# TensorE's order within a step of a pipelined attention and feed-forward kernel: values behind the scores, both probability transposes last

## The diff under test

On TensorE the values product of pair t-1 moves from behind the feed-forward product to directly behind the scores. The transposes of the second sample's probabilities of pair t move from behind the next step's scores to the end of step t, and the skip product moves ahead of both sets of transposes. On VectorE the copy of the second sample's turned probabilities moves from between the two maxima to ahead of both. Nothing is added or left out. `result` keeps its place ahead of `residual` in VectorE's order.

```diff
--- before.py
+++ after.py
@@ -329,17 +314,17 @@
                 mm.then_inc(x1_turned, 1)
 
             def rest_of_step(t, par, with_ffn=True):
+                values(t - 1, 1 - par)
                 if with_ffn:
                     ffn(t - 3, 1 - par)
-                values(t - 1, 1 - par)
                 turn_x1(t - 2)
                 kv(t + 1, 1 - par)
+                skip(t, par)
                 turn_probs(t, 0, par)
-                skip(t, par)
+                turn_probs(t, 1, par)
 
             def step(t, par):
                 pair_scores(t, par)
-                turn_probs(t - 1, 1, 1 - par)
                 rest_of_step(t, par)
 
 
@@ -373,8 +358,8 @@
             values(0, 0)
             turn_probs(1, 0, 1)
             skip(1, 1)
+            turn_probs(1, 1, 1)
             scores(2, 0, 0)
-            turn_probs(1, 1, 1)
             scores(2, 1, 0)
             rest_of_step(2, 0, with_ffn=False)
             pe.wait_ge(signs_ready, 1)
@@ -387,7 +372,6 @@
 
 
             scores(LAST - 1, 0, 0)
-            turn_probs(LAST - 2, 1, 1)
             scores(LAST - 1, 1, 0)
             values(LAST - 2, 1)
             turn_x1(LAST - 3)
@@ -571,8 +555,8 @@
                 nc.vector.tensor_copy(probs_t[:, par, 1, :], ps_probs_t[1][:, :]).then_inc(probs_t1_ready, 1)
 
             def step(t, par, with_result=True):
+                copy_probs(t - 1, 1 - par)
                 maxima(t, 0)
-                copy_probs(t - 1, 1 - par)
                 maxima(t, 1)
                 invert(t, 0)
                 if with_result:
@@ -630,8 +614,8 @@
                     step(t + odd, (1 + odd) % 2)
             step(LAST - 2, 1)
 
+            copy_probs(LAST - 2, 1)
             maxima(LAST - 1, 0)
-            copy_probs(LAST - 2, 1)
             maxima(LAST - 1, 1)
             invert(LAST - 1, 0)
             residual(LAST - 2, 2)
```

## The program it belongs to

```python
def xattn(pcd_up, pcd_down, Wq, Wk, Wv, Wskip):
    q = einsum('oc,bcn->bon', Wq, pcd_up)
    k = einsum('oc,bcm->bom', Wk, pcd_down)
    v = einsum('oc,bcm->bom', Wv, pcd_down)
    energy = einsum('bcn,bcm->bnm', q, k) / sqrt(C)      # C = 64
    attention = softmax(energy, axis=-1)
    return einsum('oc,bcn->bon', Wskip, pcd_up) + einsum('bnm,bcm->bcn', attention, v)

def ffn(x, kernel, scale):
    return scale * einsum('bsi,if->bsf', x, kernel * 2.0 - 1.0)

x = x + tanh(g_xattn[0]) * xattn(layernorm(x), ctx_1024, Wq, Wk, Wv, Wskip)
x = x + tanh(g_ffn[0]) * ffn(layernorm(x), L0_ffn_kernel, L0_ffn_scale)
```

## The kernel as it stood

| | before |
|---|---|
| time, median of 3 runs | 130.93 us (130.71 to 135.44) |
| span of the profiled execution | 128.7 us |
| PE (TensorE) busy | 122.7 us, 95% |
| DVE (VectorE) busy | 97.5 us, 76% |
| ACT (ScalarE) busy | 81.6 us, 63% |
| POOL (GpSimd) busy | 65.6 us, 51% |
| chain that ended last, PE's share | 89% |
| granted TensorE clock | 1.000 |

### Profiler output for the unedited kernel

How to read it: one execution, slowest core, us unless ns; L and a number is a source line. 1 busy time by engine, 2 the same in 40 slices (tenths; PEclk the granted TensorE clock), 3 DMA queues, 4 the chain that set the end, 5 groups by cost and what they waited for, 6 DMA issues and landing times.

```text
span 128.7 us, 2830 instructions
## 1 busy us (share of the span) xinstructions
PE 122.7 (95%) x768; PEld 74.6 (58%) x768; DVE 97.5 (76%) x243; ACT 81.6 (63%) x323; POOL 65.6 (51%) x98
## 2 busy tenths in 40 slices
PE   5899889999999999999999999999999999999991
PEld 5687565664756656565656564747374767643460
DVE  1458275778989898898979897989798976765972
ACT  3117694696869594949494949596877769641210
POOL 6327546455556565655455555564636455552400
PEclk9999999999999999999999999999999999999999
DMA  3460513003020605050505041413231200020044
GB/s 86 107 202 3 148 57 106 3 20 84 20 82 20 170 9 175 0 183 0 183 1 182 1 139 45 118 65 111 72 140 43 87 0 0 0 82 8 6 159 163
DMA packets 8138, 9.91 MB, mean 77 GB/s; under 512 B 1345, under 2 KB 4161, under 8 KB 8129
## 3 DMA queue, kind: packets, MB, share of 16 engines
q1 hardware_dynamic: 8032, 9.80, 24.0%
q0 software_dynamic: 96, 0.00, 0.1%
HBM read 5.60 MB, written 4.19 MB: 76 GB/s over the span
## 4 chain that ended last, share of the span: by engine, by line
PE 89%; DVE 5%; DMA 2%; issue 1%; SPq 1%; DVEq 0%
PE ps_ffn L298 17%; PE ps_attn L289 13%; PE ps_probs_t L320 12%; PE ps_attn L314 11%; PE ps_scores L280 9%; PE ps_scores L267 9%; PE ps_turned L328 6%; DMA wq_sb<-in_L_xattn_Wq 2%; PE ps_kv L237 2%; PE ps_kv L236 2%; PE ps_scores L298 1%; PE ps_ffn L253 1%; DVE x L527 1%; DVE x_all L669 1%; PE ps_kv L298 1%
## 5 line engine op out<-in xcount | busy, mean ns | idle before, releaser
L438 ACT ACTIVATE probs<-ps_scores,minus_max 128x128 f32<-128x128 f32 x128 | 45.1, 377 | 25.2 <-DVE minus_max L514 25.2
L701 POOL TENSOR_TENSOR probs<-probs,inv_sums 128x512 f32<-128x512 f32 x32 | 33.3, 1039 | 23.2 <-DVE inv_sums L558 23.2
L438 ACT ACTIVATION_READ_ACCUMULATOR probs<-ps_scores,minus_max 128x1 f32 x128 | 27.6, 216 | 0.0
L514 DVE TENSOR_REDUCE minus_max<-ps_scores 128x4 f32<-128x512 f32 x32 | 22.0, 687 | 5.9 <-PE ps_scores L267 3.8
L683 POOL TENSOR_TENSOR rstd<-var_eps,minus_half 128x2 f32<-128x2 f32 (+1 forms) x19 | 12.3, 648 | 24.6 <-DVE var_eps L550 24.6
L320 PE MATMUL ps_probs_t<-ident,probs 128*128 128x128 f32 x128 | 20.3, 281 | 0.1
L289 PE MATMUL ps_attn<-probs_t,keys_values 128*64 128x512 f32 x64 | 17.3, 617 | 0.5 <-DVE probs_t L571 0.4
L314 PE MATMUL ps_attn<-up,skip_w 128*128 128x512 f32 x32 | 17.2, 622 | 0.1
L453 ACT ACTIVATE up<-x_all,shift,rstd 128x512 f32 (+1 forms) x16 | 13.4, 838 | 5.8 <-POOL shift L686 5.8
L320 PEld LDWEIGHTS ps_probs_t<-ident,probs 128*128 128x128 f32 x128 | 14.0, 141 | 4.3 <-POOL probs L701 2.1
L280 PEld LDWEIGHTS ps_scores<-keys_values,up 64*128 64x128 f32 x176 | 10.7, 187 | 8.3 <-issue 8.3
(11 more groups left out here) (70 smaller groups left out, 157.9 us busy)
## 6 DMA issues: line engine op xcount, KB each, us to landing
x_all<-in_x SPq DMA_DIRECT2D x16, 256.0 KB, 2.7
out<-x_all SPq DMA_DIRECT2D x15, 256.0 KB, 2.0
ctx_in<-in_ctx SPq DMA_DIRECT2D x16, 64.0 KB, 1.8
signs_raw<-in_L_ffn_kernel SPq DMA_DIRECT2D x1, 256.0 KB, 4.1
out<-x_all SPq DMA_DIRECT2D x2, 128.0 KB, 1.7
wv_twice<-in_L_xattn_Wv SPq DMA_DIRECT2D x1, 32.0 KB, 3.8
wskip_twice<-in_L_xattn_Wskip SPq DMA_DIRECT2D x1, 32.0 KB, 3.6
wk_sb<-in_L_xattn_Wk SPq DMA_DIRECT2D x1, 16.0 KB, 2.5
```

The source lines that it names most:

```text
L438: last = nc.scalar.activation(probs[:, par, b, j, :], ps_scores[b][:, j, :], ACT.Exp, bias=minus_max[:, b, j:j + 1], accum_out=sums[:, b, ...
L514: nc.vector.tensor_reduce(minus_max[:, b, :], ps_scores[b][:, :, :], AX_X, ALU.max, negate=True).then_inc(max_ready, 1)
L701: nc.gpsimd.tensor_tensor(probs[:, par, b, :, :], probs[:, par, b, :, :], inv_sums[:, b, :, None].broadcast_to([P, NT, M]), ALU.mult).then ...
```

## A guess before measuring

TensorE was taken to bound the kernel, without a gap at 6.74 us a step. 130.9 + 9.5 (steps 3 to 13) + 1.0 (step 2) - 0.5 (drained end) = 140.9; predicted 141.0 us, range 138.5 to 143.5.

## On the chip

Change in run time: +10.9%.

The kernel got slower: 145.04 us median of 5 runs (144.7 to 148.28) against 130.71 us for the kernel before (130.65 to 135.44); the ratio is 1.1087, 95% interval 1.1063 to 1.1112. The loss is 14.3 us.

The account below looks back on a forecast made before the run.

Parts of the forecast that it names:

- TensorE would wait at the skip product for the residual: TensorE, steady steps: ready for the skip product at 4.8 us after the scores, it waits for the residual until about 5.7.
- VectorE's own queue makes a second loop of like length: VectorE, steady steps: values to result, residual, measurements and the copy the next values need also comes to about 7.6 us.
- A step of 7.6 us, 0.86 more than before: TensorE, scores to next scores: skip product and two sets of transposes follow the wait, leaving a 0.86 us gap per step.
- The sum: Step, from the scores: result 4.2 us, residual 4.95 to 5.65, next scores about 7.6; whole kernel 140.9 us.
- The term of 9.5 us for eleven steps: Steps 3 to 13 each pay the 0.86 us gap on TensorE: 11 x 0.86 = 9.5 us.
- The ends: Step 2 waits for its second division, about 1.0 us; the drained end has one set of transposes less, -0.5 us.
- The other outcome: Residual clears the bank before TensorE's skip product; steps stay 6.74 us, about 131 us in all; within 2%: chance 0.03.

## Review

### Why the prediction was right in its mechanism and wrong in its size

The main cause of the 14.3 us: on VectorE the result addition of pair t-3 stands ahead of the residual of pair t-1, and all that TensorE needs next stands behind that result in VectorE's queue. The change hurts there twice. It moves the feed-forward product, for which the result waits, behind the values product; and it moves the skip product, which waits for the residual, ahead of both sets of transposes. With the residual placed ahead of the result (x1 in five rotating slots, VectorE's and GpSimd's loops written out) and TensorE's new order kept, the kernel took 134.8 us in place of 145.0; with VectorE's loop written out but the order of the additions kept it took 140.8. GpSimd's loop and the slots were not changed by themselves.

- **TensorE would wait at the skip product for the residual: right.** The forecast was that the attention bank comes free too late, because the feed-forward product ends later and the skip product comes earlier. In the steady steps TensorE stood idle 0.9 us ahead of the skip product until the residual had run (8.2 us in 9 of them); before, it had no such wait in its steady steps.
- **VectorE's own queue makes a second loop of like length: right, and shown.** With the skip product moved between the two sets of transposes nothing was won (86.7 us for eleven steps against 86.8); with VectorE's copy of the turned probabilities moved ahead of its statistics as well, they took 83.6 us. What then held the step was the second division, whose inversion also stands behind the result.
- **A step of 7.6 us, 0.86 more than before: the step that failed, by its size.** It measured 7.9: 7.72 and 8.09 us in turn. The sum put the residual directly behind the result, and the values product directly behind the scores. In the shorter steps it was nearly right: from the start of the scores the result started at 4.16 us (4.2 in the sum), the residual at 5.05 (4.95), the skip product at 5.79 (5.7) and the next scores at 7.72 (7.6). What it had put at nothing is VectorE's loop work: 0.12 us of register work ahead of the residual in each step, and the loop end, which in every second step delays the copy by 0.34 us, so that the values product starts 1.45 us after the scores in place of 1.10. Together that is the 0.3 us a step that the sum is short of. As much register work stands ahead of the result; the sum covered it by the 0.30 us that it took there from the timeline of before, where the result stood behind an inversion, and that this came out is chance. With VectorE's loop written out the steps took 7.5 us; the same edit to the kernel before changed nothing (ratio 0.998, interval 0.995 to 1.001), so this time is on the path only in the new order. The term of 9.5 us for eleven steps measured 12.6. That the kernel with the loop written out took 140.8 us, almost the 140.9 of the sum, is luck: its eleven steps cost 8.7 us more than before and its start 1.7, where the sum had 9.5 for the steps and 0.5 for both ends.
- **The ends: too low by about 1 us.** The forecast put 1.0 us on step 2, for its second division, and took 0.5 us off the drained end for the set of transposes that is no longer in it. With the values product put back, which leaves the order of step 2 as it is in the new kernel, TensorE waited there 0.58 us for the residual and 0.38 us for the second division: the size was right, the cause only in part. But the set of transposes that left the end now stands ahead of step 3's scores, and the sum did not add it there; the start measured 1.4 to 1.7 us. The end took 26.5 us from step 14's scores in both kernels: it has one set fewer, but TensorE's matmuls now stand idle 1.13 us in step 14 until the first division is done, where the trace of before shows no such gap. 9.5, 1.0 and -0.5 became 12.6, 1.4 to 1.7 and 0; that is the 4 us by which 141.0 was too low and the range, up to 143.5, missed.
- **Both parts of the change cost.** With the values product alone put back behind the feed-forward product, the kernel took 137.5 us: its move was worth 7.6 us. The rest, 6.7 us, came with the skip product ahead of both sets of transposes (and VectorE's copy ahead of the maxima, which was not put back alone). In that run the result no longer waited for the feed-forward product but stood behind the first inversion (69.33, the result at 69.47), and TensorE still waited for the residual, 3.0 us in ten of eleven steps, because the skip product now comes two sets of transposes (0.49 us each) sooner after the scores.
- **The other outcome, about 131 us with the residual done in time, did not come,** for the reason given then: VectorE executes its instructions in program order. In one step of the new kernel the values product started at 73.71 and was done before 75, but the residual that reads it started only at 77.66, after the result addition. With the two additions exchanged in VectorE's order the steps fell to 6.94 us, but not to 6.74; in part that is the second division, which then comes last. The Trainium skill, page "Perfetto Trace Analysis", section "Tensor Engine Instruction (MATMUL, LD_WEIGHTS)", says that ScalarE, VectorE and GpSimd work through their queues strictly first in, first out; for VectorE these rows agree.

### What to carry to other kernels

When an instruction of the busiest engine moves, follow it into the queues of the engines that serve it: whatever stands there behind the instruction it feeds is delayed along with it, needed or not. If TensorE's order changes, VectorE's has to change with it; here one pair of additions in the old order cost 6 us (140.8 against 134.8, with GpSimd's loop written out in the faster one). And once an engine comes onto the path, count its loop end and its register work, which a profile taken while it had slack doesn't show as a cost.

### What was not expected of the hardware

VectorE's loop end delayed the next instruction by 0.34 us: the copy started 0.41 us after the last small statistics instruction, and 0.07 us after it in a step without a loop end. The two additions that take their slice of `x_all` by the loop counter started 0.15 and 0.14 us after what they waited for, and 0.03 and 0.02 us after it with the loop written out: about 0.12 us of register work for each, once VectorE stood on the path. The inversion, of which only the wait follows the counter, shows no such work at its line. Writing the loop out gave 4.2 us of 145.0, and nothing (0.998) where VectorE had slack. The Trainium skill, page "Advanced Engine Details and Errata", section "Control Flow Timing", gives about 108 ns for a compare with branch. In the new kernel's trace the compare with branch of VectorE's loop took 50 to 63 ns, five times, so about half of that; it, too, is only a part of the 0.34 us, with more register work of 45 and 74 ns at the loop's line.
